# A two-layer perceiver: self attention's scores by groups of 32 rows with the maximum subtracted on TensorE, and the second layer's queries with the bias added on TensorE

**Trace summary.** The page is one execution under the profiler, slowest core; times in us unless marked ns, Lnnn a source line. Parts: engine busy times, 40 slices in busy tenths (PEclk is TensorE's granted clock), DMA queues, the critical chain, the costliest instruction groups (busy, mean ns, idle before and its releaser), DMA issues.

```text
span 1150.6 us, 28454 instructions
## 1 busy us (share of the span) xinstructions
PE 1112.0 (97%) x9902; PEld 919.3 (80%) x9902; DVE 653.5 (57%) x1107; ACT 665.7 (58%) x1102; POOL 218.8 (19%) x316
## 2 busy tenths in 40 slices
PE   6999899999999999999987999999999999999998
PEld 4788688888888888888863788888887888888874
DVE  4999654444444444444364688888886444444342
ACT  1888343343433433434231488887888999999631
POOL 0000100000000000000003477777770110000030
PEclk8999899999999999999999999999999999999988
DMA  3544620101110011100445477667665897655191
GB/s 133 136 138 136 248 82 29 35 27 27 29 34 27 27 28 36 27 27 19 169 178 215 136 232 236 219 227 227 225 223 191 307 311 250 199 183 196 63 399 42
DMA packets 63577, 163.28 MB, mean 142 GB/s; under 512 B 6912, under 2 KB 8384, under 8 KB 58368
## 3 DMA queue, kind: packets, MB, share of 16 engines
q1 hardware_dynamic: 54592, 119.06, 32.2%
q0 software_dynamic: 8960, 43.87, 10.0%
HBM read 124.08 MB, written 38.80 MB: 142 GB/s over the span
## 4 chain that ended last, share of the span: by engine, by line
PE 86%; DVE 7%; issue 5%; DMA 1%; DVEq 1%; ACT 1%; POOL 0%; ACTq 0%
PE ps L707 55%; PE ps L957 8%; PE ps L891 8%; PE ps L695 2%; PE ps L742 2%; DVE wide L1456 1%; DVE wide L1464 1%; PE ps L753 1%; PE ps L757 1%; PE ps L754 1%; PE ps L755 1%; PE ps L756 1%; PE ps L1108 1%; PE ps L1279 1%; DMA wa<-ex_in 1%
## 5 line engine op out<-in xcount | busy, mean ns | idle before, releaser
L1526 DVE TENSOR_TENSOR wide<-wide,probs 128x1024 f32<-128x1024 f32 x97 | 118.9, 1226 | 225.3 <-ACT probs L549 224.9
L1456 DVE TENSOR_TENSOR wide<-ps,wide 128x512 f32<-128x512 f32 (+1 forms) x194 | 185.7, 957 | 28.2 <-PE ps L707 23.8
L534 ACT CAST wide<-ps 128x512 bf16<-128x512 f32 x294 | 161.9, 586 | 30.7 <-PE ps L707 25.7
L549 ACT ACTIVATE probs<-ps 128x512 f32<-128x512 f32 x196 | 114.7, 599 | 81.2 <-PE ps L707 81.2
L707 PE MATMUL ps<-q_ha,t_ha 128*128 128x512 f32 x392 | 157.5, 402 | 4.0 <-DVE q_le L1386 3.8
L559 ACT ACTIVATE probs<-ps 128x1024 f32<-128x1024 f32 x132 | 128.0, 1026 | 17.5 <-PE ps L707 15.5
L1464 DVE TENSOR_TENSOR wide<-wide 128x512 bf16<-128x512 bf16 (+1 forms) x194 | 108.0, 557 | 13.0 <-ACT wide L534 2.6
L707 PE MATMUL ps<-q_ab,q_hk 128*128 128x512 f32 x392 | 107.6, 395 | 1.4 <-DVE q_ab L1392 1.3
L707 PEld LDWEIGHTS ps<-q_ha,t_ha 128*128 128x128 f32 x392 | 75.7, 193 | 22.3 <-DVE q_le L1386 4.3
L544 ACT COPY weights_q<-ps 128x512 f32<-128x512 f32 x48 | 28.1, 586 | 106.0 <-PE ps L891 90.0
L1514 DVE COPY v_sb<-wide 128x256 f32<-128x256 f32 x98 | 28.7, 295 | 98.7 <-PE ps L957 97.9
(11 more groups left out here) (421 smaller groups left out, 2400.3 us busy)
## 6 DMA issues: line engine op xcount, KB each, us to landing
raw<-ctx_in SPq DMA_DIRECT2D x147, 256.0 KB, 2.7
k_mem<-q_hk SPq DMA_DIRECT2D x49, 512.0 KB, 3.0
v_mem<-probs SPq DMA_DIRECT2D x49, 256.0 KB, 3.4
wide<-v_mem SPq DMA_DIRECT2D x49, 256.0 KB, 4.0
q_le<-k_mem SPq DMA_DIRECT2D x17, 512.0 KB, 4.3
q_ab<-k_mem SPq DMA_DIRECT2D x16, 512.0 KB, 4.0
q_hk<-k_mem SPq DMA_DIRECT2D x16, 512.0 KB, 4.1
ring<-ex_in POOLq DMA_DIRECT2D x5, 1152.0 KB, 13.3
```

The lines of the kernel that those rows point to most:

```text
L534: act.copy(half16[:, c:c + 512], ps[:, back_bank(layer, q) + u, :]).then_inc(sem(f"half{layer}"), 1)
L549: act.activation(e_keep[GT * slot + j][:, u * 512:(u + 1) * 512], ps[:, s_bank[j][u], :], ACT.Exp).then_inc(sem("exp0"), 1)
L1456: dve.tensor_tensor(r, scores, r, ALU.max).then_inc(sem(f"front{layer}"), 1)
L1526: dve.tensor_tensor(run[:, 0:1024], run[:, 0:1024], e, ALU.add).then_inc(sem("lsum"), 1)
```

**Starting point.**

| What | Value |
|---|---|
| median of 3 | 1153.56 us |
| lowest and highest | 1152.36 and 1153.65 us |
| profiled execution: time, span | 1152.36 us, 1150.6 us |
| PE, PEld busy | 1112.0 (97%), 919.3 (80%) us |
| DVE, ACT, POOL busy | 653.5 (57%), 665.7 (58%), 218.8 (19%) us |
| chain that ended last | PE 86%, DVE 7%, issue 5%, DMA 1% |

**Reference program.**

```python
x = x + L0_xattn(layernorm(x), ctx)          # 8 heads of 64
x = x + L0_attn(layernorm(x), Wq, Wk, Wv, Wo)
x = x + L0_ffn(layernorm(x))                 # 16 experts, top 2, and a shared one
x = x + L1_xattn(layernorm(x), ctx, ctx, ...)  # 16 heads of 16, with biases
x = x + L1_attn(layernorm(x)); x = x + L1_ffn(layernorm(x))

def L0_attn(x, Wq, Wk, Wv, Wo):              # 16 heads of 16, 128 rows
    q, k, v = heads(x @ Wq.T), heads(x @ Wk.T), heads(x @ Wv.T)
    att = einsum('bhqd,bhkd->bhqk', q, k) / 4
    att = softmax(where(k_row > q_row, -inf, att))
    return einsum('bhqk,bhkd->bqhd', att, v).reshape(B, T, C) @ Wo.T

def L1_xattn(query, key, value, Wq, bq, ...):
    q = heads(query @ Wq + bq)               # 16 heads of 16
    return softmax(q @ k.T / 4) @ v @ Wo + bo
```

**Patch.** Self attention: the keys are spread into two column groups (even and odd head of each 32 rows) of 256 columns for each half, straight from PSUM, without a copy to `qt`. Eight matmuls, each over 32 rows (two heads), put the scores of four row groups into four banks, on top of the causal mask, which is now written first and takes the place of 14 `keep_warm` matmuls. The maxima go to `top`, a matmul with minus the identity subtracts them in PSUM, and ScalarE takes one exponential for each bank of four heads. The heads stand in another order in the banks, for which the values' index and the rows of Wo are permuted.

Second layer's queries: four matmuls of the identity with the broadcast bias, issued ahead of the transposes of x, start the banks, and the projections add to them. VectorE makes the block diagonals straight from PSUM, with the scale in the mask. ScalarE keeps the scaled queries in `qt` for the store to `q_mem`, and the second tile's scores wait for that.

```diff
@@ -79,7 +79,8 @@
 CONST["side"] = 464 + TOPK
-CONSTW = 464 + TOPK + 2
+CONST["half"] = 464 + TOPK + 2
+CONSTW = 464 + TOPK + 4
 LA = {"wq": 0, "wk": 512, "wv": 1024, "wo": 1536}
@@ -124,6 +125,7 @@
         future = sb("future", [P, P], F32R)
+        top = sb("top", [P, 16], F32R)
         probs = sb("probs", [P, W1])
@@ -217,6 +219,11 @@
         UNITS1 = (1, 2)
+
+        def bank_head(c, k):
+
+            return k // 2 * 8 + 2 * c + k % 2
+
         DEPTH1 = (4, 2)
@@ -352,7 +359,7 @@
             store_keys(1, 1)
-            sp.wait_ge(sem("q_diag"), 3)
+            sp.wait_ge(sem("q_kept"), 2)
             sp.dma_start(q_mem.rearrange("n r q -> r n q"), qt[0:CB, :].rearrange("r (n q) -> r n q", n=UNITS))\
@@ -579,6 +586,13 @@
+            def keep_queries1():
+
+                for b in range(2):
+                    act.wait_ge(sem("q_diag"), 1 + 1 + b)
+                    act.mul(qt[0:CB, b * 256:(b + 1) * 256], ps[0:CB, 4 + b, 0:256], float(HD[1]) ** -0.5)\
+                        .then_inc(sem("q_kept"), 1)
+
             def pass1(layer):
@@ -596,6 +610,7 @@
                     keep_values(0, 0, True)
+                    keep_queries1()
                 body(0, 0, True)
@@ -637,11 +652,8 @@
             for c in range(4):
-                act.wait_ge(sem("logit_a"), c + 1)
-                for h in range(4 * c, 4 * c + 4):
-                    last = act.activation(run[:, h * P:(h + 1) * P], ps[:, 2 + c, (h % 4) * P:(h % 4 + 1) * P], ACT.Exp,
-                                          bias=sm[:, h:h + 1])
-                last.then_inc(sem("prob_a"), 1)
+                act.wait_ge(sem("shift_a"), c + 1)
+                act.activation(run[:, c * 512:(c + 1) * 512], ps[:, 2 + c, :], ACT.Exp).then_inc(sem("prob_a"), 1)
             root(2)
@@ -726,13 +738,21 @@
+            def query_bias():
+
+                pe.wait_ge(sem("xq1_loaded"), 16)
+                for u in range(UNITS):
+                    bq = wx1[:, XQ1["bq"] + u:XQ1["bq"] + u + 1].to_broadcast([P, P])
+                    pe.matmul(ps[:, 4 + u // 2, u % 2 * P:(u % 2 + 1) * P], ident, bq, start=(u % 2 == 0), stop=False,
+                              skip_group_check=True)
+
             def queries1():
-                pe.wait_ge(sem("xq1_loaded"), 16)
                 for u in range(UNITS):
                         c = XQ1["wq"] + k * 512 + u * P
-                        last = mm(ps[:, 4 + u // 2, u % 2 * P:(u % 2 + 1) * P], wx1[:, c:c + P], xt[:, k * P:(k + 1) * P], k, DK)
+                        last = pe.matmul(ps[:, 4 + u // 2, u % 2 * P:(u % 2 + 1) * P], wx1[:, c:c + P],
+                                         xt[:, k * P:(k + 1) * P], start=False, stop=(k == DK - 1), skip_group_check=True)
                     if u % 2 == 1:
@@ -777,6 +797,7 @@
                     keys1(0, 0, True)
+                    query_bias()
                 turn_x(3 * layer, 3 * layer, xn, fill=(0, 8)[layer])
@@ -797,6 +818,8 @@
                         fresh = first and t < depth
+                        if layer == 1 and first and t == 1:
+                            pe.wait_ge(sem("q_kept"), 2)
                         for n in range(2 * units):
@@ -1020,14 +1043,24 @@
             last.then_inc(sem("qkv_psum"), 1)
-            keep_warm(14)
+            for c in range(4):
+                pe.matmul(ps[:, 2 + c, :].rearrange("p (h n) -> p h n", n=P), minus[:],
+                          future[:].unsqueeze(1).to_broadcast([P, 4, P]), start=True, stop=False, skip_group_check=True)
             pe.wait_ge(sem("q_a"), 1)
+            for b in range(2):
+                pe.wait_ge(sem("k_diag"), b + 1)
+                for r in range(4):
+                    rs = slice(32 * r, 32 * r + 32)
+                    last = pe.matmul(ps[:, 2 + r, b * 256:(b + 1) * 256], qt[rs, b * P:(b + 1) * P],
+                                     probs[rs, b * 256:(b + 1) * 256], start=False, stop=False, skip_group_check=True)
+                    if b == 1:
+                        last.then_inc(sem("s_a"), 1)
             for c in range(4):
-                pe.wait_ge(sem("k_diag"), c // 2 + 1)
-                mm(ps[:, 2 + c, :], qt[:, (c // 2) * P:(c // 2 + 1) * P], probs[:, c * 512:(c + 1) * 512], 0, 2)
-                mm(ps[:, 2 + c, :].rearrange("p (h n) -> p h n", n=P), minus[:],
-                   future[:].unsqueeze(1).to_broadcast([P, 4, P]), 1, 2).then_inc(sem("s_a"), 1)
-            keep_warm(5, 7)
+                pe.wait_ge(sem("logit_a"), c + 1)
+                pe.matmul(ps[:, 2 + c, :].rearrange("p (h n) -> p h n", n=P), minus[:],
+                          top[:, 4 * c:4 * c + 4].unsqueeze(2).to_broadcast([P, 4, P]), start=False, stop=True,
+                          skip_group_check=True).then_inc(sem("shift_a"), 1)
+            keep_warm(3, 7)
             for c in range(4):
@@ -1037,7 +1070,7 @@
                     h = 4 * c + k
-                    last = pe.matmul(ps[32 * k:32 * k + 32, 6, c * P:(c + 1) * P], v_sb[0][:, h * 32:(h + 1) * 32],
+                    last = pe.matmul(ps[32 * k:32 * k + 32, 6, c * P:(c + 1) * P], v_sb[0][:, bank_head(c, k) * 32:][:, 0:32],
                                      scr[:, h * P:(h + 1) * P], start=True, stop=True, skip_group_check=True)
@@ -1387,20 +1420,15 @@
             def queries1():
-                def diagonal(out, u, rows):
-                    n = rows.stop - rows.start
-                    return dve.tensor_tensor(
-                        out.rearrange("p (h q) -> p h q", h=4), qt[rows, u * P:(u + 1) * P].unsqueeze(1).to_broadcast([n, 4, P]),
-                        cst[rows, CONST["mask4"]:CONST["mask4"] + 4].unsqueeze(2).to_broadcast([n, 4, P]), ALU.mult)
-
+                mask = cst[:, CONST["mask4"]:CONST["mask4"] + 4]
                 for b in range(2):
                     dve.wait_ge(sem("q_psum"), 2 + b)
-                    for u in (2 * b, 2 * b + 1):
-                        link(dve.tensor_scalar(qt[:, u * P:(u + 1) * P], ps[:, 4 + b, u % 2 * P:(u % 2 + 1) * P],
-                                               wx1[:, XQ1["bq"] + u:XQ1["bq"] + u + 1], float(HD[1]) ** -0.5, ALU.add, ALU.mult))
-                    for u in (2 * b, 2 * b + 1):
-                        rows = slice((u % 2) * CB, (u % 2 + 1) * CB)
-                        last = diagonal((q_la, q_b)[b][rows, (u % 2) * 512:(u % 2 + 1) * 512], u, rows)
+                    for u in range(2):
+                        rows = slice(u * CB, (u + 1) * CB)
+                        last = dve.tensor_tensor(
+                            (q_la, q_b)[b][rows, u * 512:(u + 1) * 512].rearrange("p (h q) -> p h q", h=4),
+                            ps[rows, 4 + b, u * P:(u + 1) * P].unsqueeze(1).to_broadcast([CB, 4, P]),
+                            mask[rows].unsqueeze(2).to_broadcast([CB, 4, P]), ALU.mult)
                     last.then_inc(sem("q_diag"), 1)
@@ -1621,17 +1649,16 @@
             dve.wait_ge(sem("qkv_psum"), 1)
-            link(dve.tensor_copy(qt[:, D:2 * D], ps[:, 0, 0:D]))
             for b in range(2):
-                dve.tensor_tensor(probs[:, b * 1024:(b + 1) * 1024].rearrange("p (h q) -> p h q", h=8),
-                                  qt[:, D + b * P:D + (b + 1) * P].unsqueeze(1).to_broadcast([P, 8, P]),
-                                  spread(cst[:, CONST["mask8"]:CONST["mask8"] + 8], P), ALU.mult).then_inc(sem("k_diag"), 1)
+                dve.tensor_tensor(probs[:, b * 256:(b + 1) * 256].rearrange("p (s q) -> p s q", s=2),
+                                  ps[:, 0, b * P:(b + 1) * P].unsqueeze(1).to_broadcast([P, 2, P]),
+                                  spread(cst[:, CONST["half"]:CONST["half"] + 2], P), ALU.mult).then_inc(sem("k_diag"), 1)
             link(dve.tensor_copy(v_sb[0][:].rearrange("p (h w) -> p h w", w=32)[:, :, 0:16],
                 dve.wait_ge(sem("s_a"), c + 1)
-                dve.tensor_reduce(sm[:, 4 * c:4 * c + 4], ps[:, 2 + c, :].rearrange("p (h n) -> p h n", n=P), AX, ALU.max,
-                                  negate=True).then_inc(sem("logit_a"), 1)
+                dve.tensor_reduce(top[:, 4 * c:4 * c + 4], ps[:, 2 + c, :].rearrange("p (h n) -> p h n", n=P), AX, ALU.max)\
+                   .then_inc(sem("logit_a"), 1)
             for c in range(4):
@@ -1928,7 +1962,8 @@
         "const_in": np.concatenate([*first, rows(a["L0_ffn_router_b"]), tiles(a["L0_ffn_router_w"]), *last], 1),
-        "la_in": np.concatenate([tiles(a["L0_attn_" + n].T) for n in ("Wq", "Wk", "Wv", "Wo")], 1),
+        "la_in": np.concatenate([*(tiles(a["L0_attn_" + n].T) for n in ("Wq", "Wk", "Wv")),
+                                 tiles(a["L0_attn_Wo"].T.reshape(16, 16, D)[bank_order()].reshape(D, D))], 1),
         "lb_in": np.concatenate([tiles(L1["Wq"]), tiles(L1["Wk"]), tiles(L1["Wv"]), tiles(L1["Wo"]), tiles(a["L1_ffn_Wr"]),
```

(8 more changed lines are left out.)

**Estimate beforehand.** No engine was full, so the chain of waits between TensorE and VectorE was taken to count. Attention's 3.0 us and the queries' 0.5 sum to 3.5, of which 3.1 was kept: 1150.5 us, range 1148.9 to 1153.2.

**After the run.** Change in run time: -0.37%.

The changed kernel took 1149.24 us (median of 6, 1147.48 to 1150.45); the kernel before, beside it, 1153.22. The ratio is 0.9963 with a 95% interval of 0.9951 to 0.9975, so 2.9 to 5.7 us faster. The profiled execution of after took 1150.45 us, the slowest of its six, and that of before 1152.36, the fastest of its own: the two traces differ by less than the medians, and have to be compared stage by stage.

The account below looks back on a forecast made before the run.

Parts of the forecast that it names:

- The term for attention: Self attention, projections' end to the copies of transposed probabilities: copies start near 581.2 instead of 584.21, 3.0 us earlier.
- Its open point: Self attention's scores: whether 32-row matmuls run side by side, which no row showed; one after another, the gain is 1.4 us.
- two sizes in it: Self attention's chain: score matmuls by 32 rows about 0.7 us; four reductions at 0.73 us each with their gaps, to 579.7.
- Subtraction, filler and first transposes: Self attention, behind the reductions: a subtracting matmul, six filler passes and four transposes, about 1.5 us.
- The term for the queries: Second layer's queries: bias passes delay the transposes by 0.94 us, direct diagonals end the wait for scores; net gain 0.5 us.
- The deduction of 0.4 us for losses in the loops: Loops behind the changed stages: some gain may be lost there, so 3.1 us was kept of 3.5.
- The route to a slower kernel: Self attention: serial scores and, without filler, clock falling towards 1.2 GHz stretch work about 4 us; about 1156 us, slower 0.07.

**Why the prediction was right.**

**The main cause is self attention's shorter chain, 2.83 us.** From the end of the projections to the first copy of the transposed probabilities the chain took 9.08 us before and 6.25 after. Filler, scores and masks, 7.49 us in turn, became masks written early and scores of 32 rows each, 2.08 us together; the reductions and the subtraction came onto the chain for 2.98. From the sum ahead of self attention's norm to that copy it measured 12.4 us in every kernel that has the new self attention and 15.2 in those that keep the old one with its filler. With the new self attention alone, all other tiles and the queries as before, the kernel took 1149.63 us against 1152.29, a ratio of 0.9976 (0.9965 to 0.9988). How the 2.83 us divide among the pieces of the new self attention is read from the chain and not shown by a run.

**The term for attention, forecast 3.0 us, was right, though two sizes in it were off and cancelled.** Its open point, whether four matmuls on different groups of 32 rows run side by side, was answered: four such passes start within 0.02 us, and the later bunches of four are 0.22 us apart, the time of one such pass over all 128 rows. The eight matmuls, 16 passes of 256 columns, took 1.15 us; eight score passes of 512 columns with four masks had taken 4.37. The Trainium skill, "TensorE: Matmul & The Clock Gate", in Part 3 on packing small matmuls, says that matmuls that do not fill the array can run concurrently in it, each at a tile position of its own. This trace agrees, with the 1.15 us. The forecast counted the diagonals ahead of the scores and then 0.7 us of scores; in the trace the masks stand ahead of the scores and end about when the diagonals do (576.15 and 576.09), and all 1.15 us follow. The four reductions, forecast at 2.9 us with their gaps, ran back to back in 2.50. That these two sizes, 0.45 too small and 0.4 too large, nearly make up for each other is luck. Subtraction, filler and first transposes took 1.66 (forecast 1.5).

**The term for the queries, forecast 0.5 us, was mis-sized a little: 0.7.** The forecast let the bias passes delay TensorE by 0.94 us and VectorE's direct diagonals save more than that. The bias passes delayed the transposes by 0.91 us, and four diagonals straight from PSUM took 2.81 us (forecast 2.76). The first tile's scores then ran without a wait, and the stretch from the layer's summed input to the matmul pass behind these scores fell from 10.75 to 10.01 us; with the new queries alone to 10.07, while the median of that kernel fell by only 0.6 us, which its times (ratio 0.9995, 0.9978 to 1.0011) cannot tell from nothing.

**The deduction of 0.4 us for losses in the loops was not shown.** The two parts sum to 3.5 us in the traces, and that lies inside the measured 2.9 to 5.7. It does not lie inside the interval of the changed kernel measured once more, which was 5.0 to 10.1 us faster (ratio 0.9935, 0.9912 to 0.9957); what made those executions faster still is open. A loss is hinted at: with the tiles where they were, the second layer's first pass over the context took 226.6 to 226.7 us in three traces with the old queries, and 226.8 and 227.0 in the two with the new, but these are few. Larger is what goes with TensorE's granted clock elsewhere (1.00 is 2.4 GHz). The first layer's experts, the stretch behind self attention, took 45.8 and 45.9 us in the two traces with a mean clock of 0.93 there, and 46.7 to 47.6 in the six with 0.85 or 0.86; the tail, from the second layer's linear attention to the end, took 52.84 us at 0.94 and 57.41 at 0.85. Both of the quick ones in the experts have the old self attention, but so have two of the slow ones, so eight traces do not show that the change has a part in it.

**The route to a slower kernel exists, but the change does not take it.** The forecast named score matmuls that run one after another and a granted clock that falls without the filler. The scores ran side by side. With nothing but the filler removed from the kernel before, TensorE idled 1.94 us, the granted clock fell to 0.67 in part of self attention, and the stretch from the sum ahead of its norm to the copies grew from 15.22 to 15.94 us. In the changed kernel the masks fill the gap and the clock stayed at 1.00 through the same stretch. So dropping the filler by itself gains nothing: the scores start 1.0 us sooner, but scores and masks then take 6.26 us in place of 4.37 at the lower clock. In the changed kernel that 1.0 us is part of the 2.83. That the masks in its place are what kept the clock up is argued and not shown; no run left them out.

**What stays open.** The new tensor and the constants move other tiles, and with that some matmul passes in the loop of the second layer's first pass over the context took 0.113 us in place of 0.119. In one trace of the changed kernel that loop was 2.2 us shorter; in another of the same kernel, and in one with the moved tiles alone, it ran 2 to 3 us longer than before. With nothing changed but the places of the tiles the time did not move (ratio 0.9993, 0.9975 to 1.0011), and with both parts of the change but the tiles where they were the gain remained (1148.44 us against 1153.37). How much the places add on average to the changed kernel is not settled, nor which of the two additions does it.

**What to carry to other kernels.**

Look for work that can be put ahead of a wait, as the masks here: they run while VectorE makes the diagonals and keep TensorE busy in place of filler, whose removal alone gained nothing. Heads of a small dimension need no block diagonal over 128 rows; spread over 32 they cost a quarter of VectorE's columns, and their score matmuls run side by side. Where a change is worth 0.3%, compare several traces stage by stage, with the granted clock of each stage beside its time: one pair of traces would have credited 2.2 us to a loop that gave them back in the next execution, and the last stretch alone differed by 4.6 us with the clock.

**What the runs showed of the hardware.**

Four float32 matmuls on different groups of 32 rows ran at the pace of one: four passes of 256 columns start within 0.02 us, and later bunches of four follow each other after 0.22 us, as single passes over 128 rows do. Two stages with the same code ran at different granted clocks from execution to execution: the first layer's experts took 45.8 us at a mean of 0.93 and 47.0 at 0.85, the last stretch 52.84 at 0.94 and 57.41 at 0.85.

The pace of some matmuls depended on where the tiles lie in SBUF: the same passes of a group's second tile took 0.113 or 0.119 us, split exactly by the kernels with moved and unmoved tiles (three and five traces). With moved tiles the loop also had two rates, 4.61 and 4.71 us for a group; after a few groups it settled on one and kept to it. In the faster one a single instruction of GpSimd's five was longer, while VectorE's bf16 pass over `wide` ran (`t_la`, 1.14 to 1.21 us in place of 0.74); in the slower one both steps of `t_b` were (1.11 in place of 0.61, and 1.07 to 1.29 in place of 0.73), again beside that pass, and GpSimd waited for nobody but itself, from which it is read that GpSimd set the rate.
